# Edge-row statistics as running sums on ScalarE instead of bn_stats on VectorE, in a fused graph-attention and quantised-FFN kernel

### What does this kernel compute?

```python
def _L0_gnn_ref(h, src, dst, ...):            # h = layernorm(x)
    q = (h @ Wq).reshape(n, H, DK)            # k, v alike
    e = jnp.einsum('ehd,ehd->eh', k[src], q[dst]) / np.sqrt(DK)
    m = jax.ops.segment_max(e, dst, num_segments=n)
    ex = jnp.exp(e - m[dst])
    z = jax.ops.segment_sum(ex, dst, num_segments=n)
    a = jax.ops.segment_sum((ex / z[dst])[:, :, None] * v[src], dst, num_segments=n)
    x = _layernorm(h + a.reshape(n, DM) @ Wo, ln1_g, ln1_b)
    f = jax.nn.relu(x @ W1 + b1) @ W2 + b2
    return _layernorm(x + f, ln2_g, ln2_b)
...
x = x + _L0_gnn_ref(_layernorm(x), src, dst, ...)
x = x + _L0_ffn_ref(_layernorm(x)[None], L0_ffn_w_up, L0_ffn_w_down)[0]
```

### What was edited?

VectorE's `edge_stats` (four bn_stats, four bn_aggr for an edge unit, in the unit's first step) is removed. ScalarE copies each gathered tile in place with a running sum over the row (`edge_sums`), at the end of the last step of the unit before; at the start of the unit's first step it turns the sums into negative means and takes the squares of the centred rows with a running sum (`edge_squares`), each square behind a semaphore of the one before. GpSimd's `edge_scale` no longer forms the negative mean and scales the sum of squares by 1/D. The last trip of ScalarE's hardware loop over edge units is written out, since the last unit has no following one.

```diff
-            def edge_stats(i):
-                dve.wait_ge(egl, 64 * i + 64)
-                for j in range(4):
-                    V.bn_stats(est[:, j, :], eg[:, j, :]).then_inc(eb_s, 1)
-                for j in range(4):
-                    dve.wait_ge(eb_s, 4 * i + 1 + j)
-                    dve.nop(nofuse=True)
-                    V.bn_aggr(emv[:, j, :], est[:, j, :]).then_inc(emv_s, 1)
...
-                step(*m_step(h, r, 0), gaps={"E": now(edge_stats), "F1": before(edge_exponents)})
+                step(*m_step(h, r, 0), gaps={"F1": before(edge_exponents)})
...
+            def edge_sums(i):
+                act.wait_ge(egl, 64 * i + 64)
+                for j in range(4):
+                    A.activation(eg[:, j, :], eg[:, j, :], ACT.Copy, accum_out=esum[:, j:j + 1]).then_inc(eb_s, 1)
+
+            def edge_squares(i):
+                act.wait_ge(eb_s, 4 * i + 4)
+                at_least(act, er_s, i)
+                A.activation(emn[:], esum[:], ACT.Copy, scale=-1.0 / D).then_inc(emn_s, 1)
+                act.wait_ge(emn_s, i + 1)
+                for j in range(4):
+                    if not isinstance(i, int) or i + j > 0:
+                        act.wait_ge(emv_s, 4 * i + j)
+                    A.activation(ejunk[:], eg[:, j, :], ACT.Square, bias=emn[:, j:j + 1],
+                                 accum_out=ess[:, j:j + 1]).then_inc(emv_s, 1)
...
-            def m_body(h, r, first=False, last=False):
+            def m_body(h, r, first=False, last=False, final=False):
                 i = 2 * h + r
+                following = lambda f, *a: nothing if last or final else lambda: f(i + 1, *a)
...
-                step(*m_step(h, r, 0), gaps={"start": before(edge_kq, 3), "um": before(edge_v, 0), "q2T": now(edge_norm),
-                                             "sq2": before(edge_v, 1), "qm": before(edge_exp)})
+                step(*m_step(h, r, 0), gaps={"start": seq(before(edge_kq, 3), now(edge_squares)),
+                                             "um": before(edge_v, 0), "q2T": now(edge_norm), "sq2": before(edge_v, 1), "qm": before(edge_exp)})
...
-                step(*m_step(h, r, 2), gaps={"xT": now(edge_kq, 2)})
-
+                step(*m_step(h, r, 2), gaps={"xT": now(edge_kq, 2), "qm": following(edge_sums)})
+
+            edge_sums(0)
             m_body(0, 0, first=True)
...
-            with act.Fori(2, M_ITERS // 2) as h:
+            with act.Fori(2, M_ITERS // 2 - 1) as h:
                 m_body(h, 0)
                 m_body(h, 1)
+            m_body(M_ITERS // 2 - 1, 0)
+            m_body(M_ITERS // 2 - 1, 1, final=True)
...
-                G.tensor_scalar(emn[:], emv[:, :, 0], -1.0, 0.0, ALU.mult, ALU.add)
-                G.tensor_scalar(etr[:, i, :], emv[:, :, 1], 1.0, EPS, ALU.mult, ALU.add).then_inc(etr_s, 1)
+                G.tensor_scalar(etr[:, i, :], ess[:], 1.0 / D, EPS, ALU.mult, ALU.add).then_inc(etr_s, 1)
```

More of the change, by code:

```diff
@@ L119, in gnn_ffn_kernel @@
         eg = sb([P, 4, D])
-        est, emv, erm = sb([P, 4, 6]), sb([P, 4, 2]), sb([P, 4])
+        esum, ess, erm, ejunk = sb([P, 4]), sb([P, 4]), sb([P, 4]), sb([P, D], BF16)
         etr, er = sb([P, M_ITERS, 4]), sb([P, M_ITERS, 4])
@@ L152, in gnn_ffn_kernel @@
             "G_c", "q2_s", "q2_pe", "q2T_s", "dn_s", "res_s"))
-        egl, eb_s, emv_s, etr_s, er_s, eh_s = (sem(n) for n in ("egl", "eb_s", "emv_s", "etr_s", "er_s", "eh_s"))
+        egl, eb_s, emn_s, emv_s, etr_s, er_s, eh_s = (sem(n) for n in ("egl", "eb_s", "emn_s", "emv_s", "etr_s", "er_s", "eh_s"))
         et_pe, hTe_s, qk_pe, kq_s, prod_s, e_pe = (sem(n) for n in ("et_pe", "eT_s", "qk_pe", "kq_s", "prod_s", "e_pe"))
```

### What did one profiled run look like?

How to read it: one execution, slowest core, us unless ns; L and a number is a source line. 1 busy time by engine, 2 the same in 40 slices (tenths; PEclk the granted TensorE clock), 3 DMA queues, 4 the chain that set the end, 5 groups by cost and what they waited for, 6 DMA issues and landing times.

```text
span 743.3 us, 11800 instructions
## 1 busy us (share of the span) xinstructions
PE 603.0 (81%) x3218; PEld 433.5 (58%) x3218; DVE 606.7 (82%) x1615; ACT 435.3 (59%) x803; POOL 532.0 (72%) x664
## 2 busy tenths in 40 slices
PE   0094999999989988989999889889469999999620
PEld 0083777667666766766776667667345555555410
DVE  3404589999899899899897989997987999999861
ACT  0020658577487585585675676865556667676630
POOL 3774577888778778778787788776676777777631
PEclk9997999999899898998998999989869999999765
DMA  6602222213213223223132132223132433423111
GB/s 109 193 5 84 74 62 64 88 57 99 71 57 100 70 92 119 71 73 97 56 98 72 56 99 70 84 85 114 56 114 85 139 114 116 138 95 103 43 44 50
DMA packets 35677, 63.47 MB, mean 85 GB/s; under 512 B 15322, under 2 KB 20442, under 8 KB 35585
## 3 DMA queue, kind: packets, MB, share of 16 engines
q0 software_dynamic: 17280, 51.97, 22.2%
q1 hardware_dynamic: 18344, 10.95, 5.2%
HBM read 37.09 MB, written 21.06 MB: 78 GB/s over the span
## 4 chain that ended last, share of the span: by engine, by line
PE 44%; DVE 20%; issue 16%; ACT 8%; POOL 6%; DMA 3%; DVEq 1%; SPq 1%; ACTq 0%; POOLq 0%
PE bank L1075 16%; PE bank L1115 7%; PE bank L998 6%; PE bank L980 4%; PE bank L1093 3%; DVE sb L426 2%; PE bank L1018 2%; DVE sb L373 2%; ACT sb L632 2%; DVE sb L363 2%; PE bank L1106 1%; PE bank L1007 1%; ACT sb L625 1%; POOL out_dram L835 1%; DVE sb L516 1%
## 5 line engine op out<-in xcount | busy, mean ns | idle before, releaser
L1075 PE MATMUL bank<-sb 128*128 128x256 f32 x640 | 155.4, 400 | 0.7 <-ACT sb L692 0.7
L1075 PEld LDWEIGHTS bank<-sb 128*128 128x128 f32 x640 | 125.6, 201 | 20.3 <-ACT sb L692 1.1
L826 POOL DMA_INDIRECT sb<-in_x_dram,sb x80 | 88.2, 1103 | 30.8 <-issue 27.5
L835 POOL DMA_INDIRECT out_dram<-sb x80 | 83.0, 1037 | 33.4 <-issue 22.8
L625 ACT ACTIVATE sb<-sb 128x512 int16<-128x512 f32 x80 | 60.7, 805 | 69.1 <-POOL sb L812 69.1
L796 POOL TENSOR_TENSOR sb<-sb 128x1024 f32<-128x1024 f32 x40 | 94.4, 2361 | 8.9 <-DVE sb L363 8.9
L647 ACT ACTIVATE sb<-bank,sb 128x256 f32<-128x256 f32 x160 | 77.1, 562 | 21.1 <-PE bank L980 20.7
L998 PE MATMUL bank<-sb 128*96 128x256 f32 x320 | 86.3, 417 | 0.8 <-issue 0.8
L801 POOL TENSOR_TENSOR sb<-sb 128x6 f32<-128x6 f32 x41 | 57.3, 1398 | 34.1 <-DVE sb L394 33.8
L1093 PE MATMUL bank<-sb 128*128 128x256 f32 x320 | 75.7, 390 | 0.8 <-ACT sb L719 0.8
L1115 PE MATMUL bank<-sb 128*128 128x512 f32 x160 | 73.2, 600 | 0.0
(11 more groups left out here) (180 smaller groups left out, 1248.4 us busy)
## 6 DMA issues: line engine op xcount, KB each, us to landing
sb<-sb SPq DMA_DIRECT2D x10, 512.0 KB, 3.2
sb<-in_x_dram,sb POOLq DMA_INDIRECT x120, 3.6
out_dram<-sb POOLq DMA_INDIRECT x80, 3.0
sb<-in_L_gnn_Wk_dram SPq DMA_DIRECT2D x1, 1024.0 KB, 7.4
sb<-in_L_gnn_Wq_dram SPq DMA_DIRECT2D x1, 1024.0 KB, 9.7
sb<-in_L_gnn_Wv_dram SPq DMA_DIRECT2D x1, 1024.0 KB, 8.6
sb<-in_L_gnn_Wo_dram SPq DMA_DIRECT2D x1, 1024.0 KB, 6.8
sb<-in_dst_dram SPq DMA_DIRECT2D x1, 390.6 KB
```

What stands on the lines that cost most here:

```text
L826: G.indirect_dma_start(xin[par][:, j, :], None, x[:, :], bass.IndirectOffsetOnAxis(ap=rows_i[:, 2 * u + j:2 * u + j + 1], axis=0)).then_in ...
L835: G.indirect_dma_start(out[:, :], bass.IndirectOffsetOnAxis(ap=sct_i[:, 2 * u + j:2 * u + j + 1], axis=0), res[par][:, j, :], None, bounds ...
L1075: last = T.matmul(EB[m % 2][:, side * ROWS:(side + 1) * ROWS], w[:, k, m * P:(m + 1) * P], hT[:, side, k, :], start=(k == 0), stop=(k == K ...
```

### What were the times without the change?

| | before |
|---|---|
| time, median of 3 runs | 740.77 us (740.58 to 742.41) |
| the profiled execution: its time; span | 745.05 us; 743.3 us |
| mean granted TensorE clock of it | 0.918 of full speed |
| busy: TensorE / VectorE / ScalarE / GpSimd | 81% / 82% / 59% / 72% |
| chain that ended last: TensorE / VectorE / issue / ScalarE / GpSimd | 44% / 20% / 16% / 8% / 6% |

### What was expected?

No engine alone was the limit; it passes between TensorE, VectorE and ScalarE. A relu 4.4 us late less 2.7 us of VectorE relief leaves 1.7 us per unit, 15 us over nine units: 756 us, range 740 to 769.

### Faster or slower?

Change in run time: +2.3%.

| | before | after |
|---|---|---|
| time, median | 740.67 us (4 runs, 739.62 to 742.41) | 757.62 us (4 runs, 755.28 to 762.15) |
| ratio, 95% interval | | 1.0232 (1.0204 to 1.0261) |
| span of the profiled execution | 743.3 us | 757.3 us |
| granted TensorE clock, mean | 0.918 | 0.915 |

What follows compares the result with a forecast made beforehand.

Steps and rivals of the forecast that it cites:

- the relu behind them starts 4.4 us late: Start of an edge unit's first step on ScalarE: added block moves the relu from 358.26 to 362.7 us.
- 2.7 us of relief per unit: VectorE in a unit's first step: four bn_stats and four bn_aggr removed, some 2.7 us less to spend.
- the strongest way to the other side: TensorE has other work, ScalarE catches up in gaps, 1.36 us return in nine units: 728.5 us; faster given 0.17.
- 1.7 us in each of nine alike units: Steady edge units: relu 4.4 us late less VectorE's 2.7 us leaves 1.7 us per unit, 15 us over nine.
- the 46 that the prediction read: Steady part of the edge pipeline: each of ten units takes three steps, about 46 us.
- The copies were put at 2.84 us: ScalarE, end of the third step: four copies with a sum, priced like squares at 0.71 us each, 2.84 us.
- the squares with the small operation were put at 3.7: ScalarE, start of the next first step: four semaphore-chained squares 3.4 us by estimate, small operation with its wait 0.3 us.

### Why was the prediction right, and where it was not?

The forecast was 756 us, slower, and 757.6 us was measured. Its direction and its mechanism held; one step of its sum did not, and that the sum came so close is in part luck.

**The main cause: a block of ScalarE work ahead of a relu on which the first step of each edge unit hangs.** The forecast said that copies and squares stand one behind the other, at the end of one step and the start of the next, and that the relu behind them starts 4.4 us late. In the changed kernel's trace the relu comes 6.3 us behind the quantisation instead of 2.7, 3.6 us later, and VectorE waits for it 3.48 us in that unit and 32.4 us in eight. Runs show that it is the place: with VectorE's statistics kept and the same block added ahead of the relu the kernel took 767.5 us, and with the block's squares in an idle stretch of the second step 745.2 us, beside 742.7 us for the kernel before. With the statistics of edge units 4 to 9 alone on ScalarE the kernel took 753.0 us with the squares ahead of the relu, and 744.3 us with them later in the step and the relu on time. So of the 17 us the place of the squares in the six loaded units is worth 8.6; the first four units are worth 5.6 to 7.3, and 2.8 stay.

**What VectorE gives back.** The forecast took 2.7 us of relief per unit off the late relu. In unit 7 the step that began with the late relu was 384.71 - 371.90 = 12.8 us long instead of 373.75 - 358.26 = 15.5, which is that 2.7 us; the first step of unit 7 loses 3.6 - 2.7 = 0.9 us, not 1.7. With the statistics left out and nothing put on ScalarE the kernel took 733.2 us, 9 us less than the 742.7 of the kernel before beside it; TensorE's wait for VectorE at the end of the step fell from 1.36 to 0.26 us. As the strongest way to the other side the forecast named ScalarE catching up in its gaps, for 12.2 us less. Even with no ScalarE work at all 9.4 us less was measured, with an interval that just reaches 12.2 (ratio down to 0.9824).

**The step that failed: 1.7 us in each of nine alike units.** The traces have it otherwise, as the relus show, of which each step has one on ScalarE.

- Before the first relu the changed kernel is 3.0 us behind, and no late relu can have done that, as the first two edge units have none in their first step. There GpSimd waits for the squares, 4.2 us, before it can form the scale, and scatters into a table stand behind this in its fixed order: the last of them starts at 54.98 us instead of 52.33, and the chain to the first relu goes through it. Copies and squares on ScalarE are two passes, 8.0 us from the gathered rows to the normalisation, where bn_stats was one, 5.3 us. With the same block added on ScalarE and the statistics kept on VectorE, GpSimd was not held, and the first relu was 0.4 us late. The forecast had no term for this.
- In unit 2 the changed kernel loses 0.3 us, in unit 3 3.9 us.
- In the six loaded units, 4 to 9, it loses 6.8 us in the trace, 1.1 us each. By the medians of the kernel with only these units on ScalarE it is 11.4 us or 1.9 us each. The forecast's 1.7 us lies between.

Eight units have a relu in their first step, and not nine. A loaded unit takes 51.8 us (259.08 us in five units), not the 46 that the prediction read. With the squares later in the step, all of the loss but 2.8 us vanished when the first four units went back to VectorE (752.7 to 744.3 us). The prediction read one loaded unit and multiplied it; the start, by a mechanism that it did not have, cost 3.0 us, about what the sum put on two units. The sum fits better than its parts.

**ScalarE's prices.** The copies were put at 2.84 us and took 2.45 (0.61 us each, where a square takes 0.71 to 0.72); the squares with the small operation were put at 3.7 and took 3.5. That the relu was late by 3.6 and not 4.4 us is mostly this.

**What stays open.** The share of the clock. It was 0.918 of full speed before and 0.915 after in the profiled executions, which says little: in 13 later runs of the kernel before it was 0.927 in the median, in the four of the changed kernel 0.909 to 0.921. A step with a low clock costs some 3 us (18.88 us at 0.82, 15.95 at 1.00), and the variants have it in different steps: the kernel before ran units 2 and 3 at 1.00 throughout, the one with the squares later at 0.93. Whether the change brings such steps about or only meets them wasn't tried, and so the 3.9 us of unit 3 can't be divided between the late relu and the clock.

VectorE was the busiest engine of the kernel before, at 82% of the span, and ScalarE the least busy of the four at 59%. The Trainium skill, Perfetto Trace Analysis, in Optimizing Scalar/DVE Operations, says that if VectorE is saturated "offloading some work to Scalar (or even GPSIMD) may make sense". This case's runs bound it: the relief was worth 9 us at most, and every form of the move that was tried was slower than leaving it alone, by 2.8 us at the best.

### What carries over to other kernels?

Before moving work to a less busy engine, look in its timeline at the stretch where the work would stand: what there is idle ahead of the next instruction that others wait for is what fits, and the rest is paid by all of them. Two passes that stand at the end of one step and the start of the next are one block. Look at a loaded step and at the start of the pipeline apart: at the start, ask which engine waits for the moved work and what else stands behind that wait in its order. And before a difference between two traces is put down to the kernel, compare the granted clock of the same step in both.

### What was not expected of the hardware?

A ScalarE copy of 128 x 512 f32 in place with a running sum took 0.61 us where a square with bias and sum took 0.72 us. Reading the accumulator shows as 0.19 us of its own, but it begins before the end of the copy, and back to back the copies came every 0.61 us. Squares with a semaphore between them came every 0.84 us, squares without one every 0.71 us, though both stand on the same engine. A step of the pipeline that took 15.6 to 15.95 us at a granted clock of 1.00 took 18.88 us at 0.82.
